# Order of TensorE's work in a graph kernel's last pass: one pair of stages per block in place of two, and three mask pairs of sixteen made by ScalarE

## The chip, the cores and the metric

The kernel runs on one core of a Trainium2 chip. The metric is the device time of one execution in microseconds (us), taken as the median over runs. The engines are TensorE (PE in the profile, with its weight loads as PEld), VectorE (DVE), ScalarE (ACT), GpSimd (POOL) and SyncE (SP, whose queue here issues the loads of the matrix).

## The reference

`x` is 4096 x 64, `adj` is 4096 x 4096 with few entries, none of them negative in these inputs (a diagonal that is always there, and about 0.1% beside it). Four graph layers follow one another, each on `h = relu(layernorm(x))`, each added to `x`:

```
x = x + (1 - 0.1 * h - 0.01 * sum(h * (adj @ h), axis=1))
x = x + (adj @ h) @ weight
x = x + adj @ (h @ W) + b
# last layer, A = adj without its diagonal:
support = [(A > 0) @ h, (A < 0) @ h]
edge_output = gru(support, h)
att = softmax over each row of: e_plus where A > 0, e_minus where A < 0, -9e15 elsewhere
      # e_plus, e_minus = leaky_relu of one number per row, from (A > 0) @ hw and (A < 0) @ hw
node_output = gru((att * A) @ hw, h)
x = x + diag(adj) * edge_output + diag(adj) * node_output
```

Since e_plus is one number per row, the last layer needs of the matrix only the plain product `A @ h`, the mask product `(A > 0) @ h` and counts. The kernel has a second version of its last pass for matrices with negative entries; a flag worked out on the chip selects it, and with these inputs it does not run.

## The kernel before

The matrix, transposed, is cut into 8 blocks of 512 output rows, each block into 4 units of 2 MB (8 chunks of 128 x 512, fp32). SP's queue loads units into a ring of 6 slots, and the matrix is gone through three times (`pass0`, `pass1`, `pass2` of the TensorE program; the change is in the third only). In each pass the units stream through TensorE as the moving operand. A load into a slot waits until the unit that lay there has been used: in the last pass until its four mask pairs have been multiplied (`pairs_used`, L304).

In the last pass TensorE does for each unit `plain_products` (L508: 8 products with the fp32 rows `H3`, 64 columns each, which the profile shows as two records each; even and odd chunks go to the two halves of the array) and `mask_products` (L524: 8 products with `H3HL`, 128 columns, fp32r, one record each, whose moving operand is the mask tile `pos`). A *pair* is two chunks of one unit: one mask instruction makes both mask tiles, a block has sixteen pairs, and `pos` has room for six (POS = 12 tiles). Pair m can be made once pair m - 6 has been used. In the kernel before every pair is made on VectorE, by `mask` (L986):

```
dve.tensor_scalar(pos[:, at_:at_ + 2, :], ring[:, slot, q:q + 2, :], 0.0, None, ALU.is_gt).then_inc(masked, 1)
```

The order on TensorE in blocks 0 to 6 is written out by hand (L535 on): plain products of two units, mask products of the same two, plain products of the other two, a wait for `t_ready` of the block before, four small products that transpose the block's rows (`turn_h3`), mask products of the other two, then `hidden_gates`, `attended_gates`, `gates_above`. The last block has an order of its own (`last_block`), which the change leaves alone.

Beside that, for the block before: VectorE does the small steps of the attention and the two gated cells (`d1` to `d6`), ScalarE their exponential and tanh (`a1` to `a4`) and a bias (`put_bias`). For the block in hand: after its last plain product ScalarE copies the half sums across partitions (`save_a`), VectorE adds them (`fold_rows`), which `attended_gates` waits for; ScalarE copies the transposed rows (`save_hT`); after the last mask product ScalarE copies (`save_p`) and VectorE adds (`fold_masks`), which `gates_above` waits for. Each engine does its instructions in order, so a step that waits holds up what stands behind it. GpSimd clears the diagonal in the one unit of each block that has it, after that unit has landed, and stores results.

Of the kernel before, what the change touches and what calls it, by code (L numbers as in the profile page):

```python
# [12 lines left out]
ACT = mybir.ActivationFunctionType  # L13
# [10 lines left out]
IT = 4  # L24
BLK = IT * P
UC = 8
# [12 lines left out]
POS = 12  # L39
LATE = (5, 4)  # L40
PUT_OFF = (5, 2)
WAKE = 14

TAIL_AT = {2: 2, 3: 3}

# [44 lines left out]
def gnn_stack(nc, x, at, weights, biases, out):  # L90
# [24 lines left out]
    with ExitStack() as ctx:  # L115
# [3 lines left out]
        def sem(name):  # L119
            return ctx.enter_context(nc.semaphore(name))  # L120
# [81 lines left out]
        prod_made = sem("prod_made")  # L202
        prod_taken = sem("prod_taken")
        masked = sem("masked")
        sums_a = sem("sums_a")
        half_saved = sem("half_saved")
        gates_copied = sem("gates_copied")
# [55 lines left out]

        def diag_unit(b):
            return b // 2

        def first_tail(p):
            return PS[:, 7 - p, 0:IT * D].rearrange("p (t d) -> p t d", d=D)
# [75 lines left out]
        def _(pe):  # L344
# [133 lines left out]
            def turn_h3(b, bank):  # L478
                for it in range(IT):
                    half = slice(D * (it % 2), D * (it % 2) + D)  # L480
                    ins = pe.matmul(PS[half, bank, it // 2 * P:(it // 2 + 1) * P], H3[:, b * IT + it, :], ident[:],
                                    start=True, stop=True)
                ins.then_inc(hT_made, 1)
# [40 lines left out]
            def mask_products(k):  # L524
                u = uses[2 * PER + k][2]
                j = k % UN
                for q in range(UC):
                    if q % 2 == 0:
                        pe.wait_ge(masked, (k * UC + q) // 2 + 1)
                    ins = pe.matmul(PS[:, ACC_P, :], H3HL[:, u * UC + q, :], pos[:, (k * UC + q) % POS, :],  # L530
                                    start=j == 0 and q == 0, stop=j == UN - 1 and q == UC - 1)
                    if q % 2 == 1:
                        ins.then_inc(pairs_used, 1)

            def pass2():  # L535
                pe.wait_ge(rows_ready, 2 * NB - 1)
                for b in range(NB - 1):
                    k = b * UN
                    plain_products(k)
                    plain_products(k + 1)  # L540
                    mask_products(k)
                    mask_products(k + 1)
                    plain_products(k + 2)
                    if b == 0:
                        pe.wait_ge(rows_ready, 2 * NB)
                    plain_products(k + 3)
                    if b > 0:
                        pe.wait_ge(t_ready, b)
                    else:
                        open_banks(4, 8)  # L550
                    turn_h3(b, 0)
                    mask_products(k + 2)
                    mask_products(k + 3)
                    hidden_gates(b)
                    attended_gates(b)
                    gates_above(b)
                last_block(NB - 1)
# [99 lines left out]
        def _(act):  # L657
# [47 lines left out]
            def save_hT(b, bank):  # L705
                act.wait_ge(hT_made, b + 1)
                nc.scalar.copy(hT[:], PS[:, bank, 0:IT // 2 * P].rearrange("p (k n) -> p k n", n=P)).then_inc(hT_saved, 1)

            def a1(v, G, n):
                act.wait_ge(v_ready, v + 1)  # L710
                nc.scalar.activation(E[:, 0:n, :], V[:, 0:n, :], ACT.Exp)
                nc.scalar.activation(TH[:, 0, 0:n, :], G[:, :, E_RZ:E_RZ + 2 * D], ACT.Tanh, scale=0.5).then_inc(e_ready, 1)
# [44 lines left out]
            def save_p(b):  # L757
                act.wait_ge(pairs_used, (b + 1) * UN * UC // 2)
                cross(1, ACC_P, masks_crossed)

            def pass2():
                for b in range(NB):
                    if b > 0:
                        a1(b - 1, G4, IT)
                        a2(b - 1, U4, IT)
                        a3(b - 1, IT)
                        a4(b - 1, IT)
                    put_bias(b, G4, IT)
                    if b < NB - 1:
                        save_a(b)  # L770
                    else:
                        nc.scalar.copy(T1[:, :, 2 * D:G3], b_in_sb.rearrange("p (o d) -> p o d", o=1).to_broadcast([P, IT, D]))
                        save_half(0)
                    save_hT(b, 0)
                    save_p(b)
                a1(NB - 1, G4, IT)
                copy_gates()
                act.wait_ge(edge_pn_ready, 1)
                nc.scalar.activation(last[:, 0, 2], last[:, 0, 1], ACT.Tanh).then_inc(edge_n_ready, 1)
                a3_half(0)  # L780
                save_half(1)
                a4_half(0)
                a3_half(1)
                a4_half(1)
# [45 lines left out]
        def _(dve):  # L830
# [155 lines left out]
            def mask(m):  # L986

                k, q = divmod(2 * m, UC)
                n = 2 * PER + k
                _, b, u, slot = uses[n]  # L990
                if q == 0:
                    wait_unit(dve, n)
                    if u == diag_unit(b):
                        dve.wait_ge(diag_cleared, b + 1)
                if 2 * m >= POS:
                    dve.wait_ge(pairs_used, m + 1 - POS // 2)
                at_ = 2 * m % POS
                dve.tensor_scalar(pos[:, at_:at_ + 2, :], ring[:, slot, q:q + 2, :], 0.0, None, ALU.is_gt).then_inc(masked, 1)  # L998
# [14 lines left out]
            def d1(v, t, G, n):  # L1013
                dve.wait_ge(tail_ready, 2 * NB + v + 1)
                ev = G[:, :, SCORE:SCORE + 2]
                dve.tensor_scalar(V[:, 0:n, 0:2], ev, ALPHA, None, ALU.mult)
                dve.drain()
                dve.tensor_tensor(V[:, 0:n, 0:2], V[:, 0:n, 0:2], ev, ALU.max)
                dve.drain()
                dve.tensor_tensor(V[:, 0:n, 0:2], V[:, 0:n, 0:2], pen[:, t, :], ALU.add)  # L1020
                dve.memset(V[:, 0:n, 2:3], NEG_INF)
                dve.drain()
                dve.tensor_reduce(sm[:, 0, 0:n], V[:, 0:n, :], AX_X, ALU.max)
                dve.drain()
                dve.tensor_tensor(V[:, 0:n, :], V[:, 0:n, :], last_dim(sm[:, 0, 0:n], n, 3), ALU.subtract).then_inc(v_ready, 1)
# [103 lines left out]
            def pass2():  # L1129
                def masks(b, lo, hi):  # L1130
                    for m in range(b * UN * UC // 2 + lo, min(b * UN * UC // 2 + hi, PER * UC // 2)):
                        mask(m)

                masks(0, 0, 6)
                tail2(NB - 1)
                for b in range(NB - 1):
                    t = slice((b - 1) * IT, b * IT)
                    if b > 0:
                        d1(b - 1, t, G4, IT)
                        d2(b - 1, t, IT)  # L1140
                        d3(b - 1, G4, IT, False)
                        d4(b - 1, G4, IT)
                    masks(b, 6, 8)
                    if b > 0:
                        d5(b - 1, t, IT)
                        d6(t, IT)
                    masks(b, 8, 14)
                    fold_rows(b)
                    masks(b, 14, 19)
                    fold_masks(b)  # L1150
                    masks(b, 19, 22)
                b, t = NB - 1, slice((NB - 2) * IT, (NB - 1) * IT)
                d1(b - 1, t, G4, IT)
                d2(b - 1, t, IT)
                masks(b, 6, 8)
                d3(b - 1, G4, IT, False)
                d4(b - 1, G4, IT)
                masks(b, 8, 15)
                d5(b - 1, t, IT)
                masks(b, 15, 16)  # L1160
                d6_sums(IT)
                fold_masks(b)
                d6_result(t, IT)
                v, t = NB - 1, slice((NB - 1) * IT, NB * IT)
                every = slice(0, IT)
                half_diagonal(t)
                d1(v, t, G4, IT)
                d2(v, t, IT)
                dve.wait_ge(gates_copied, 1)
                last_edge(t)  # L1170
                add_h(0, every)
                node_half(0)
                candidates_half(0)
                add_h(1, HALVES[0])
                dve.wait_ge(edge_n_ready, 1)
                add_n(0, every)
                node_half(1)
                finish_half(0)
                candidates_half(1)
                add_h(1, HALVES[1])  # L1180
                finish_half(1)
# [130 lines left out]
```

## Time and profile before

| | us |
|---|---|
| median of 3 runs | 579.2 (578.73 to 579.44) |
| the profiled execution | 578.81 |
| its span, first to last instruction | 576.8 |
| last pass, first plain product to the end | 362.4 to 576.8 |
| blocks 1 to 6 of it | 390.80 to 540.89 |
| TensorE busy | 563.1 (98%) |
| VectorE busy | 395.8 (69%) |
| ScalarE busy | 222.7 (39%) |

Times in the views count from the span's first instruction. A busy share is an average over the whole program; the matmuls are pipelined, so a record's own length (for instance 0.39 us) is longer than the distance between the starts of two neighbours.

### The profile page before, as it was taken

To read this page: it belongs to the slowest core of one execution; us is meant where nothing else is said; L and a number is where in the kernel's file an instruction comes from. 1 tells how busy PE (TensorE), PEld (TensorE's weight loads), DVE (VectorE), ACT (ScalarE), POOL (GpSimd) and SP (SyncE) were. 2 spreads that over 40 slices of the span, in tenths; PEclk is the share of its full clock that TensorE was granted. 3 is DMA by queue.
4 is the path that set the end of the run, shared out by engine and by line. 5 is a ranking of instruction groups with operands and counts; after the bars stand their busy time and mean duration, and the time that the engine had idled before them with its cause. 6 is when DMAs were issued, how large, how long until landed. Compare 5 with 4: busy or idle time off the path is not lost.

```text
span 576.8 us, 6805 instructions
## 1 busy us (share of the span) xinstructions
PE 563.1 (98%) x2424; PEld 255.6 (44%) x2424; DVE 395.8 (69%) x795; ACT 222.7 (39%) x348; POOL 16.6 (3%) x47
## 2 busy tenths in 40 slices
PE   8999999999999999999999999999999999999994
PEld 2335334444344443344335433444545555454762
DVE  5799998992769553759873033637876878777786
ACT  5899777600183820538500000023132231312331
POOL 0000000000000000000000000000020101010100
PEclk9999999999999999999999999999999999999997
DMA  8999897989996007999999992186979779798200
GB/s 308 425 397 408 372 374 280 380 336 425 430 431 259 0 2 312 430 428 427 416 366 428 431 427 124 24 348 280 393 312 395 306 305 369 312 383 327 94 10 10
DMA packets 14118, 180.01 MB, mean 312 GB/s; under 512 B 1664, under 2 KB 1792, under 8 KB 3584
## 3 DMA queue, kind: packets, MB, share of 16 engines
q1 hardware_dynamic: 13680, 178.48, 76.3%
q0 software_dynamic: 400, 1.05, 0.5%
q8 instruction: 20, 0.33, 0.2%
q14 instruction: 18, 0.15, 0.1%
HBM read 178.48 MB, written 1.05 MB: 311 GB/s over the span
## 4 chain that ended last, share of the span: by engine, by line
PE 79%; DVE 12%; ACT 5%; DVEq 2%; issue 1%; DMA 0%; POOL 0%
PE PS L396 28%; PE PS L517 17%; PE PS L459 15%; PE PS L530 10%; DVE tally L897 6%; ACT H_buf L672 3%; PE PS L388 2%; PE PS L490 2%; PE PS L357 1%; PE PS L570 1%; PE PS L360 1%; PE PS L497 1%; PE PS L505 1%; DVE tally L895 1%; DVEq L893 1%
## 5 line engine op out<-in xcount | busy, mean ns | idle before, releaser
L396 PE MATMUL PS<-ring,H_buf 128*128 128x512 f32 x448 | 195.3, 594 | 0.0
L897 DVE SCALAR_TENSOR_TENSOR tally<-ring,tally 128x2048 bf16<-128x2048 f32 x56 | 128.4, 2293 | 5.5 <-issue 1.3
L396 PEld LDWEIGHTS PS<-ring,H_buf 128*128 128x128 f32 x448 | 84.2, 190 | 105.6 <-issue 105.5
L684 ACT ACTIVATE pos<-ring 128x2048 fp32r<-128x2048 f32 x64 | 122.3, 1911 | 5.8 <-DMA ring<-in_at 0.7
L517 PE MATMUL PS<-ring,H_buf 128*64 128x512 f32 x448 | 99.4, 595 | 0.6 <-issue 0.6
L998 DVE TENSOR_SCALAR pos<-ring 128x1024 fp32r<-128x1024 f32 x128 | 80.1, 688 | 6.3 <-issue 3.8
L459 PE MATMUL PS<-ring,H_buf 128*64 128x512 f32 x384 | 84.4, 594 | 0.0
L530 PE MATMUL PS<-pos,H3HL 128*128 128x512 f32 x256 | 63.8, 400 | 0.7 <-DVE pos L998 0.6
L517 PEld LDWEIGHTS PS<-ring,H_buf 128*64 128x64 f32 x448 | 30.9, 137 | 60.6 <-issue 60.6
L530 PEld LDWEIGHTS PS<-pos,H3HL 128*128 128x128 f32 x256 | 46.6, 188 | 18.6 <-issue 7.4
L459 PEld LDWEIGHTS PS<-ring,H_buf 128*64 128x64 f32 x384 | 26.8, 137 | 52.3 <-issue 52.0
L660 ACT ACTIVATE st<-st,eps_sb 128x4 f32<-128x4 f32 x16 | 4.8, 297 | 102.3 <-DVE st L846 102.3
L941 DVE TENSOR_TENSOR X<-X,PS 128x256 f32<-128x256 f32 x8 | 3.4, 421 | 57.8 <-PE PS L357 37.1
L692 ACT COPY saved<-PS 128x512 f32<-128x512 f32 x15 | 8.7, 580 | 84.3 <-PE PS L396 48.8
L733 ACT COPY saved<-PS 64x256 f32<-64x256 f32 x15 | 5.5, 369 | 70.9 <-PE PS L517 45.3
L412 PE MATMUL PS<-ring,H_buf 128*64 128x512 f32 x128 | 29.0, 598 | 1.8 <-DMA ring<-in_at 1.7
L388 PE MATMUL PS<-ring,H_buf 128*64 128x512 f32 x128 | 28.3, 595 | 0.0
L325 POOL TENSOR_SCALAR_AFFINE_SELECT ring<-ring 128x128 f32<-128x128 f32 x32 | 9.8, 338 | 515.9 <-PE PS L459 348.9
L672 ACT ACTIVATE H_buf<-X,work 128x64 f32<-128x64 f32 x64 | 22.1, 427 | 4.2 <-DVE work L881 4.2
L926 DVE TENSOR_TENSOR X<-X,PS 128x256 f32<-128x256 f32 x8 | 3.3, 416 | 27.2 <-PE PS L360 23.0
L1001 DVE TENSOR_TENSOR saved<-PS,saved 64x256 f32<-64x256 f32 x15 | 6.3, 417 | 22.5 <-ACT saved L734 22.5
L702 ACT COPY PS<-W 128x1800 f32<-128x1800 f32 x8 | 13.2, 1655 | 14.0 <-PE PS L475 14.0
(140 smaller groups left out, 388.3 us busy)
## 6 DMA issues: line engine op xcount, KB each, us to landing
ring<-in_at SPq DMA_DIRECT2D x82, 2048.0 KB, 11.2
ring<-in_at SPq DMA_DIRECT2D x8, 512.0 KB, 8.3
W<-in_weights SPq DMA_DIRECT2D x1, 1012.0 KB, 21.8
out<-X POOLq DMA_DIRECT2D x7, 128.0 KB, 4.2
X<-in_x SPq DMA_DIRECT2D x2, 256.0 KB, 3.2
X<-in_x SPq DMA_DIRECT2D x1, 512.0 KB, 11.7
T<-in_biases SPq DMA_DIRECT2D x1, 225.0 KB, 22.9
out<-X POOLq DMA_DIRECT2D x2, 64.0 KB, 1.9
```

The source lines that it names most:

```text
L388: ins = pe.matmul(PS[half, bank, :], rows[:, u * UC + q, :], ring[:, slot, q, :], start=first and q < 2, stop=last and q >= UC - 2)
L396: ins = pe.matmul(PS[:, bank, :], H_buf[:, u * UC + q, (0, D)[k - 1]:(2 * D, 3 * D)[k - 1]], ring[:, slot, q, :], start=first and q == 0, ...
L412: ins = pe.matmul(PS[half, layer, :], (H0, H1)[layer][:, c, :], ring[:, slot, q, :], start=u == 0 and q < 2, stop=u == UN - 1 and q >= UC - 2)
L459: ins = pe.matmul(PS[half, 4 + i % 2, :], H2[:, c, :], ring[:, slot, q, :], start=j == 0 and q < 2, stop=j == UN - 1 and q >= UC - 2)
L490: pe.matmul(G4[:, it, 0:HID], hT[half, it // 2, :], whid_sb[half, :], start=False, stop=False, skip_group_check=True)
L517: ins = pe.matmul(PS[half, ACC_A, :], H3[:, u * UC + q, :], ring[:, slot, q, :], start=j == 0 and q < 2, stop=j == UN - 1 and q >= UC - 2)
L530: ins = pe.matmul(PS[:, ACC_P, :], H3HL[:, u * UC + q, :], pos[:, (k * UC + q) % POS, :], start=j == 0 and q == 0, stop=j == UN - 1 and q ...
L672: nc.scalar.activation((H0, H1)[layer][:, u * UC + q, :], X[:, u * UC + q, :], ACT.Relu, bias=group_st[:, n, q, 6:7], scale=group_st[:, n, ...
L684: nc.scalar.activation(pos[:, 0:4, :], ring[:, uses[n][3], h * 4:h * 4 + 4, :], ACT.Sign, accum_out=sgn_col[:, at_ + h:at_ + h + 1]).then_ ...
L702: nc.scalar.copy(G[:, :, 0:GATES], gbias_sb.rearrange("p (o g) -> p o g", o=1).to_broadcast([P, n, GATES]))\
L897: ins = dve.scalar_tensor_tensor(tally4[:], A, 0.0, tally4[:], ALU.is_gt, ALU.add)
L998: dve.tensor_scalar(pos[:, at_:at_ + 2, :], ring[:, slot, q:q + 2, :], 0.0, None, ALU.is_gt).then_inc(masked, 1)
```

## The change

Three things change in the last pass. In blocks 1 to 6 TensorE does the plain products of all four units, the transposing products, and then the mask products of all four; block 0 keeps its order, but its wait for the last normalised rows stands one unit earlier. Of each block's sixteen pairs in blocks 1 to 6, pairs 8, 11 and 14 are made on ScalarE, with `Sign` in place of a comparison (the entries are not negative), between `save_hT` and `save_p`; they count on a semaphore of their own. And VectorE's order follows: it ends a block with four pairs of the next one made instead of six, makes pairs 4 and 5 while it waits within `d1` to `d3`, and pairs 6 on only after `fold_rows`.

```
+ACT_PAIRS = (8, 11, 14)
...
         masked = sem("masked")
+        masked_by_act = sem("masked_by_act")
...
+        pairs_by_act = [b * UN * UC // 2 + m for b in range(1, NB - 1) for m in ACT_PAIRS]
+        def wait_mask(eng, m):
+            made = sum(n <= m for n in pairs_by_act)
+            if m in pairs_by_act:
+                eng.wait_ge(masked_by_act, made)
+            else:
+                eng.wait_ge(masked, m + 1 - made)
...
                 j = k % UN
                 for q in range(UC):
                     if q % 2 == 0:
-                        pe.wait_ge(masked, (k * UC + q) // 2 + 1)
+                        wait_mask(pe, (k * UC + q) // 2)
                     ins = pe.matmul(PS[:, ACC_P, :], H3HL[:, u * UC + q, :], pos[:, (k * UC + q) % POS, :],
                                     start=j == 0 and q == 0, stop=j == UN - 1 and q == UC - 1)
                     if q % 2 == 1:
...
                     k = b * UN
                     plain_products(k)
                     plain_products(k + 1)
-                    mask_products(k)
-                    mask_products(k + 1)
+                    if b == 0:
+                        mask_products(k)
+                        mask_products(k + 1)
+                        pe.wait_ge(rows_ready, 2 * NB)
                     plain_products(k + 2)
-                    if b == 0:
-                        pe.wait_ge(rows_ready, 2 * NB)
                     plain_products(k + 3)
                     if b > 0:
                         pe.wait_ge(t_ready, b)
                     else:
                         open_banks(4, 8)
                     turn_h3(b, 0)
+                    if b > 0:
+                        mask_products(k)
+                        mask_products(k + 1)
                     mask_products(k + 2)
                     mask_products(k + 3)
                     hidden_gates(b)
...
                 act.wait_ge(hT_made, b + 1)
                 nc.scalar.copy(hT[:], PS[:, bank, 0:IT // 2 * P].rearrange("p (k n) -> p k n", n=P)).then_inc(hT_saved, 1)
+            def mask(m):
+                k, q = divmod(2 * m, UC)
+                n = 2 * PER + k
+                _, b, u, slot = uses[n]
+                wait_unit(act, n)
+                if u == diag_unit(b):
+                    act.wait_ge(diag_cleared, b + 1)
+                act.wait_ge(pairs_used, m + 1 - POS // 2)
+                at_ = 2 * m % POS
+                nc.scalar.activation(pos[:, at_:at_ + 2, :], ring[:, slot, q:q + 2, :], ACT.Sign).then_inc(masked_by_act, 1)
...
                         nc.scalar.copy(T1[:, :, 2 * D:G3], b_in_sb.rearrange("p (o d) -> p o d", o=1).to_broadcast([P, IT, D]))
                     save_hT(b, 0)
+                    for m in pairs_by_act:
+                        if m // (UN * UC // 2) == b:
+                            mask(m)
                     save_p(b)
...
             def pass2():
                 def masks(b, lo, hi):
                     for m in range(b * UN * UC // 2 + lo, min(b * UN * UC // 2 + hi, PER * UC // 2)):
-                        mask(m)
+                        if m not in pairs_by_act:
+                            mask(m)
                 masks(0, 0, 6)
                 tail2(NB - 1)
-                for b in range(NB - 1):
+                masks(0, 6, 14)
+                fold_rows(0)
+                masks(0, 14, 19)
+                fold_masks(0)
+                masks(0, 19, 20)
+                for b in range(1, NB - 1):
                     t = slice((b - 1) * IT, b * IT)
-                    if b > 0:
-                        d1(b - 1, t, G4, IT)
-                        d2(b - 1, t, IT)
-                        d3(b - 1, G4, IT, False)
-                        d4(b - 1, G4, IT)
-                    masks(b, 6, 8)
-                    if b > 0:
-                        d5(b - 1, t, IT)
-                        d6(t, IT)
-                    masks(b, 8, 14)
+                    d1(b - 1, t, G4, IT)
+                    masks(b, 4, 5)
+                    d2(b - 1, t, IT)
+                    masks(b, 5, 6)
+                    d3(b - 1, G4, IT, False)
+                    d4(b - 1, G4, IT)
+                    d5(b - 1, t, IT)
+                    d6(t, IT)
                     fold_rows(b)
-                    masks(b, 14, 19)
+                    masks(b, 6, 18)
                     fold_masks(b)
-                    masks(b, 19, 22)
+                    masks(b, 18, 20)
                 b, t = NB - 1, slice((NB - 2) * IT, (NB - 1) * IT)
                 d1(b - 1, t, G4, IT)
+                masks(b, 4, 5)
                 d2(b - 1, t, IT)
-                masks(b, 6, 8)
+                masks(b, 5, 8)
                 d3(b - 1, G4, IT, False)
                 d4(b - 1, G4, IT)
                 masks(b, 8, 15)
```

## Rows read from the trace of the kernel before

**Rows 1.** The page: the span, and TensorE's busy time.

```profile
span 576.8 us, 6805 instructions
...
PE 563.1 (98%) x2424; PEld 255.6 (44%) x2424; DVE 395.8 (69%) x795; ACT 222.7 (39%) x348; POOL 16.6 (3%) x47
```

**Rows 2.** Busy time by stretches: block 2, clock, DMA share, GB/s.

```profile
415.82:440.83 25.01, 25.01 (x130) 12.83 (x132) 19.30 (x46) 6.72 (x14) 3.41 (x5) 1.00 0.86 341
```

**Rows 3.** The chain that ended last, through block 2: start, us, what.

```profile
415.82 7.02 PE PS L517 x32
422.84 3.85 PE PS L530 x16
426.69 7.02 PE PS L517 x32
433.71 0.44 PE PS L481 x8
434.14 3.89 PE PS L530 x16
438.04 1.49 PE PS L490 x8
439.53 0.65 PE PS L505 x8
440.18 0.66 PE PS L497 x8
```

**Rows 4.** The same chain in the second pass: 64 products without a switch.

```profile
276.98 13.88 PE PS L459 x64
```

**Rows 5.** TensorE's timeline inside block 2's first mask stage, from 424.1.

```profile
423.80 2.89 PE L530 MATMUL PS<-pos,H3HL 128*128 128x512 f32 x12
```

**Rows 6.** The same stage, its last four records alone.

```profile
425.62 1.07 PE L530 MATMUL PS<-pos,H3HL 128*128 128x512 f32 x4
```

**Rows 7.** TensorE's timeline, end of block 0's second mask stage, idle before.

```profile
386.58 1.33 PE L530 MATMUL PS<-pos,H3HL 128*128 128x512 f32 x4 [0.60 <-DVE pos L998]
```

**Rows 8.** VectorE's timeline, end of block 2: start, us, instruction, idle before.

```profile
434.53 0.42 DVE L1001 TENSOR_TENSOR saved<-PS,saved 64x256 f32<-64x256 f32 x1 [1.69 <-ACT saved L734]
...
435.42 3.10 DVE L998 TENSOR_SCALAR pos<-ring 128x1024 fp32r<-128x1024 f32 x5
```

**Rows 9.** ScalarE's timeline, end of block 2.

```profile
433.75 0.37 ACT L733 COPY saved<-PS 64x256 f32<-64x256 f32 x1 [7.62 <-PE PS L517]
...
434.52 0.37 ACT L707 COPY hT<-PS 128x256 f32<-128x256 f32 x1
438.07 0.37 ACT L733 COPY saved<-PS 64x256 f32<-64x256 f32 x1 [3.17 <-PE PS L530]
```

**Rows 10.** Groups of ScalarE, whole run: count, busy us, mean ns, idle before.

```profile
L684 ACT ACTIVATE pos<-ring 128x2048 fp32r<-128x2048 f32 x64 | 122.3, 1911 | 5.8 <-DMA ring<-in_at 0.7
...
L801 ACT ACT_TABLE_LOAD x1 | 1.3, 1283 | 0.8 <-PEq L1302 0.8
...
L690 ACT COPY saved<-PS 128x1024 f32<-128x1024 f32 x1 | 1.0, 993 | 0.0
```

**Rows 11.** ScalarE's timeline, end of block 0: the second of two table loads.

```profile
388.72 1.28 ACT L711 ACT_TABLE_LOAD   x1
392.96 0.21 ACT L711 ACTIVATE E<-V 128x12 f32<-128x12 f32 x1 [2.96 <-DVE V L1025]
```

**Rows 12.** The queue of SP, from 526.5: the issue of one unit's load.

```profile
526.77 0.33 SPq L309 DMA_DIRECT2D ring<-in_at  x1
```

**Rows 13.** GpSimd's timeline: it clears the diagonal in that unit, once landed.

```profile
538.65 1.02 POOL L325 TENSOR_SCALAR_AFFINE_SELECT ring<-ring 128x128 f32<-128x128 f32 x4 [23.56 <-DMA ring<-in_at]
```

**Rows 14.** VectorE in block 7: the first pairs it makes there.

```profile
545.19 1.29 DVE L998 TENSOR_SCALAR pos<-ring 128x1024 fp32r<-128x1024 f32 x2 [0.66 <-PE PS L530]
```

**Rows 15.** VectorE in block 0: the last normalised rows.

```profile
369.65 0.42 DVE L950 TENSOR_TENSOR H3HL<-H_buf,H3HL 128x256 fp32r<-128x256 f32 x1
```

**Rows 16.** TensorE in block 0: its second plain stage.

```profile
374.49 7.09 PE L517 MATMUL PS<-ring,H_buf 128*64 128x512 f32 x32
```

## The prediction, made before the result was known

> **What bounds the kernel now.** I read the page first, for the engine that is busiest: TensorE, all but 2% of the span [rows 1]. A busy share says little of matmuls that overlap, so the second view is the busy time by stretches: in block 2 of the last pass TensorE is busy in all of 25.01 us at a granted clock of 1.00 (2.4 GHz), VectorE in 19.30 and ScalarE in 6.72 [rows 2]; the five other blocks from 1 to 6 look the same. The third is the chain that ended last: from block 1 to block 6 it never leaves TensorE, and its pieces are the stages of the hand-written order, a plain stage (7.02), a mask stage (3.85), a plain stage (7.02), the transposing products (0.44), a mask stage (3.89) and three short stages (1.49, 0.65, 0.66) [rows 3]. They add up to 25.02, the period. So in these blocks work taken off VectorE is worth nothing by itself, and only what shortens TensorE's own sequence counts.
>
> The change takes no matmul away. But the order of stages has a price. In the chain of the second pass 64 products of the plain stage's form (128 rows, 64 columns, 512 wide) run without a switch in 13.88 [rows 4], where two plain stages of 32 take 14.04 [rows 3]. In a mask stage the last twelve records take 2.89 and the last four 1.07, so eight more cost 1.82, or 0.2275 each [rows 5, 6]; sixteen at that pace are 3.64, and the stage takes 3.85 or 3.89 [rows 3]. Each switch thus costs 0.15 to 0.25 us over the steady pace, and the new order has one plain-to-mask and one mask-to-plain switch less per block.
>
> **The change, part by part.**
> *Plain products of four units together.* They follow the short stages as before: 13.88 in place of 14.04 [rows 3, 4], 0.16 less.
> *Mask products of four units together.* They stand behind the transposing products, as the 3.89 stage does now. That stage with sixteen records more at 0.2275 is 3.89 + 3.64 = 7.53, where the two now take 7.74 [rows 3, 5, 6]: 0.21 less. The trace shows no mask stage over 16 records, so this has bounds: nothing at all is saved if the pace falls back with each unit; and if the steady pace were that of the 64 plain records, 13.88/64 = 0.217 [rows 4], the sum would be 3.89 + 3.47 = 7.36, or 0.38 less. I take 0.21, the row of the same operation.
> The period becomes 13.88 + 0.44 + 7.53 + 1.49 + 0.65 + 0.66 = 24.65, 0.37 less; six blocks give 2.2 us.
>
> *VectorE and the first mask pairs.* This is where a gain could be lost: pairs 0 to 5 are ready ahead, but pair 6 now comes only after `fold_rows`. That step waits for ScalarE's copies of the half sums; today it begins with VectorE idle for 1.69, and the mask behind it starts at 435.42, 1.28 after the mask stage's start at 434.14 [rows 3, 8]. The plain products' end, which starts this chain, keeps its distance from the stage. Five masks take 3.10, 0.62 each [rows 8], so pair 6 is ready 1.9 after the stage's start, pair 7 at 2.5, 9 at 3.1, 12 at 4.4, 15 at 5.6. TensorE goes through the first eight pairs in 3.89, 0.486 each [rows 3], and then 0.455: it wants pair 6 at 2.9, 7 at 3.4, 9 at 4.4, 12 at 5.7, 15 at 7.1. The least margin is 0.9 and it grows. Without it a late pair costs its lateness and a new start of the stage: in block 0 one idle of 0.60 is followed by four records in 1.33 where four take 1.07 [rows 6, 7], 0.26 more. Queued behind these masks are `fold_masks` and through it `gates_above`; pairs 0 and 1 of the next block, ahead of it, are made by 6.9, before the stage's end at 7.53.
>
> *ScalarE's three pairs.* They stand behind the copy of the transposed rows, which ends at 434.89, 0.75 after the stage's start [rows 3, 9]. A Sign of 1024 columns is not in the trace: its bounds are the 0.99 of a copy of 1024 columns and the 1.91 of a Sign of 2048 [rows 10]. I take 1.0, since a copy has the width. Pair 8 needs pair 2 used (1.5), so it is ready at 2.6 and wanted at 3.9; pair 11 at 4.0 against 5.3; pair 14 at 5.4 against 6.6. Behind them stands `save_p`, which waits for the stage's end at 7.53; today ScalarE is idle for 3.17 there [rows 9], which is the cover. At 1.91 the cover is gone: pair 11 would come 0.2 late and pair 14 0.3 late, with two restarts 1.0 us per block.
>
> *Moved waits.* The wait for the last normalised rows in block 0 comes one unit earlier, ahead of the stage at 374.49; the rows are complete at 370.07 [rows 15, 16]: nothing, with 4.4 to spare. `t_ready` is asked for 13.88 after the block's start in place of 17.89. ScalarE, which makes it, had done that and the bias behind it 7.62 before 433.75, or 10.3 after the block's start [rows 3, 9]: nothing, with 3.6 to spare.
>
> *Loads.* A block's first unit gives its slot back after four pairs of the long stage, at 13.88 + 0.44 + 4 x 0.486 = 16.3, and its second at 18.2; today at 7.02 + 1.93 = 8.9 and 10.9 [rows 3]. The loads into these slots are the next block's third and fourth unit. The row of such a fourth unit shows 11.9 from issue to first use on GpSimd [rows 12, 13], so it would be there at 30.1 and cleared (1.02) at 31.1; it is wanted at 24.65 + 10.4 = 35.1. The load in front of it has the same distance. Nothing, with 4 us to spare.
>
> *The last block.* VectorE makes two pairs more in it (4 and 5) and one less just before it, 0.62 in all. Today it stands idle for 0.66 before pair 6, until TensorE has used pair 0 [rows 14]; that hides it, and what follows keeps its time. If not, up to 0.62 goes onto the end, because the last steps run on VectorE.
>
> **The sum.** 2.2 less: the profiled execution's 578.81 becomes 576.6 (span 576.8 to 574.6), and the median, 0.4 above that execution, 579.2 becomes 577.0. A measurement of this kernel can tell about 0.2%, 1.2 us, from no change. By the bounds of the two stages the saving lies between 0.16 and 0.54 per block, 1.0 to 3.2 in all.
>
> **Rivals.**
> *A mask pair comes late (slower).* If VectorE reaches pair 6 more than 0.9 later than the sum has it, because it hangs behind `fold_rows`, every block pays the excess and 0.26. From 0.11 of excess the gain of 0.37 is used up; at 0.5 it is 0.76 per block, 0.39 x 6 = 2.3 over before, 581.5. For it: the fold is a hard gate, with ScalarE's two copies in front of it. Against: three rows give its time, and the margin grows along the stage. 7%.
> *ScalarE's Sign is as dear as its upper bound (slower).* 1.0 per block lost against 0.37 gained: 583. Against: the longest Sign row has twice the columns. 2%.
> *The switches cost nothing that is saved (same).* If the slow first records belong to each unit's new weights, not to the switch, under 0.2 per block is left, 578.0 to 579.2. Against: the steady pace is reached within a stage that spans two units [rows 5, 6]. 8%.
> *Loads late (slower).* From 4 us of extra delay in the landing; each us then costs one per block. 1%: 580 or more.
> *Masks at the plain pace (faster still).* 0.54 per block, 576.0. Against: the last twelve records show 0.2275 steadily. 3%.
>
> The Trainium skill, "TensorE: Matmul & The Clock Gate", section "Back-to-back issue gap", has such a rule: 512 columns at the full clock start about 215.7 ns apart. By it sixteen masks more take 3.45, and the sum is 3.4 less, 575.8. The trace differs by 12 ns per mask record [rows 5, 6], which is why that rival has so little.
>
> *A change of ScalarE's function table (slower).* Sign has so far run beside Sqrt; Exp and Tanh have a load of their own. Were Sign not in their set, each block would have two loads of 1.28. The one for Exp ran 2.96 ahead of its operation, in a wait [rows 11], so it is hidden; the one for Sign would move pair 8 from 2.6 to 0.75 + 1.28 + 1.0 = 3.0, still ahead of 3.9. So it costs nothing by the row; a bad case that puts pair 8 behind 3.9 by 0.5 gives 0.76 per block again, 581.5. Against it: between the load at the start and the one at 388.72, Sqrt, Sign and copies alternate without another [rows 10, 11]. 1%.
>
> The Trainium skill, "ScalarE: Activation LUTs", section "What ACT_TABLE_LOAD costs", adds a drain to each switch, 2.66 in all; by that price pair 8 would be ready at 4.4 and late by 0.5, the bad case just named. The trace has the 1.28 of the load, and no row of it holds the drain.
>
> **How the numbers follow.** The forecast has 78%, the others 7, 2, 8, 1, 3 and 1. The predicted time is 577.0. The range goes from 575.9, just under the faster rival, to 578.6, half way into the case where little is saved; it leaves out the slower cases (11%) and half of that one. Faster: the forecast and the masks at the plain pace, 81%; same: 9%, with a rival that costs just what is gained; slower: 10%.
>
> **What would show it.** The period of blocks 2 to 6 in the chain is 24.6 to 24.7; a plain stage of 64 records takes 13.9 and a mask stage of 32 takes 7.5, with steady starts 0.2275 apart and no idle time in it. ScalarE's Sign takes about 1.0 and no table load stands in blocks 1 to 6. VectorE idles 2 to 3 us before `fold_rows`: eight pairs (5.0) no longer stand ahead of it, two (1.2) do that fall into waits, and the fold comes 4.0 earlier. The end, from the last block's start on, keeps its 35.9 us. The prediction is wrong if TensorE's timeline breaks the mask stage at pairs 6 to 8, if the long stage shows a second slow start in its middle, or if block 7 gets longer.

## The result, and the profile after

The changed kernel takes 576.85 us in the median of six runs (576.22 to 577.22), beside 579.23 for the kernel before; the ratio is 0.9958, with a 95% interval of 0.9945 to 0.9971. That is 2.4 us faster, where 577.0 was forecast.

The page after, its span and its line of engines, answers to [rows 1]. VectorE has 10.4 us less to do, ScalarE 19.1 more; TensorE is still busy for 98% of a shorter span.

```profile
span 574.4 us, 6818 instructions
...
PE 560.8 (98%) x2424; PEld 256.9 (45%) x2424; DVE 385.4 (67%) x777; ACT 241.8 (42%) x366; POOL 15.4 (3%) x47
```

The chain that ended last, through block 2 of the changed kernel and to the start of block 7 (start, us, what), answers to [rows 3]. The four long pieces of a block have become two.

```profile
415.39 13.88 PE PS L529 x64
429.27 0.44 PE PS L493 x8
429.71 7.48 PE PS L542 x32
437.19 1.49 PE PS L502 x8
438.68 0.65 PE PS L517 x8
439.33 0.66 PE PS L509 x8
439.99 13.88 PE PS L529 x64
...
538.38 3.60 PE PS L585 x32
```

The period is 439.99 - 415.39 = 24.60, where it was 25.02. The plain products take 13.88 in place of 7.02 + 7.02, the mask products 7.48 in place of 3.85 + 3.89, and every other piece has kept its length: 0.16 and 0.26 less. Block 1 starts at 390.77 (390.80 before) and block 7 at 538.38 (540.89 before), so the six blocks give 2.48 us. From block 7 on the span has 36.0 us left, where it had 35.9: nothing was given back there.

TensorE's timeline inside block 2's mask stage, once from 432 on and once from 435.5 on, answers to [rows 5, 6].

```profile
431.81 5.38 PE L542 MATMUL PS<-pos,H3HL 128*128 128x512 f32 x23
```
```profile
435.21 1.98 PE L542 MATMUL PS<-pos,H3HL 128*128 128x512 f32 x8
```

Fifteen records more cost 3.40: 0.227 each, with no idle time and no slow start at a unit's border. VectorE's timeline at the same place answers to [rows 8], ScalarE's to [rows 9].

```profile
430.09 0.42 DVE L1031 TENSOR_TENSOR saved<-PS,saved 64x256 f32<-64x256 f32 x1 [2.60 <-ACT saved L761]
430.52 0.43 DVE L1032 TENSOR_TENSOR saved<-PS,saved 64x256 f32<-64x256 f32 x1
430.98 5.51 DVE L1028 TENSOR_SCALAR pos<-ring 128x1024 fp32r<-128x1024 f32 x9
```
```profile
430.08 0.37 ACT L722 COPY hT<-PS 128x256 f32<-128x256 f32 x1
431.39 1.06 ACT L734 ACTIVATE pos<-ring 128x1024 fp32r<-128x1024 f32 x1 [0.94 <-PE PS L542]
432.75 1.06 ACT L734 ACTIVATE pos<-ring 128x1024 fp32r<-128x1024 f32 x1 [0.29 <-PE PS L542]
434.11 1.06 ACT L734 ACTIVATE pos<-ring 128x1024 fp32r<-128x1024 f32 x1 [0.30 <-PE PS L542]
437.23 0.37 ACT L760 COPY saved<-PS 64x256 f32<-64x256 f32 x1 [2.05 <-PE PS L542]
```

VectorE waits 2.60 for the crossed sums and then makes its masks without a pause, from 1.27 after the stage's start. Each Sign on ScalarE waits until TensorE has freed its two tiles, and the last of them is done at 435.17, 5.5 after the stage's start and 2.0 before the stage ends.

### The profile page after: what moved, and what is told of

The parts are those of the page before. It is cut to its first block, busy times and chain, and to the rows that moved or that the text cites. A ratio compares the mean times of both kernels' runs of the same rounds, so it can differ in the third digit from the quotient of the medians.

```text
span 574.4 us, 6818 instructions
## 1 busy us (share of the span) xinstructions
PE 560.8 (98%) x2424; PEld 256.9 (45%) x2424; DVE 385.4 (67%) x777; ACT 241.8 (42%) x366; POOL 15.4 (3%) x47
## 4 chain that ended last, share of the span: by engine, by line
PE 79%; DVE 12%; ACT 2%; DMA 2%; DVEq 2%; issue 1%; SPq 1%; POOL 0%
PE PS L408 28%; PE PS L529 17%; PE PS L471 15%; PE PS L542 10%; DVE tally L927 6%; PE PS L400 2%; DMA X<-in_x 2%; PE PS L502 2%; ACT H_buf L687 1%; PE PS L369 1%; PE PS L585 1%; PE PS L372 1%; SPq L304 1%; PE PS L509 1%; PE PS L517 1%
## 5 line engine op out<-in xcount | busy, mean ns | idle before, releaser
L1028 DVE TENSOR_SCALAR pos<-ring 128x1024 fp32r<-128x1024 f32 x110 | 69.6, 690 | 6.5 <-issue 4.1
L542 PE MATMUL PS<-pos,H3HL 128*128 128x512 f32 x256 | 61.8, 396 | 0.7 <-DVE pos L1028 0.6
L734 ACT ACTIVATE pos<-ring 128x1024 fp32r<-128x1024 f32 x18 | 19.2, 1065 | 9.2 <-PE PS L542 9.2
## 6 DMA issues: line engine op xcount, KB each, us to landing
X<-in_x SPq DMA_DIRECT2D x1, 512.0 KB, 10.9
```

The costliest lines, as they stand in the source:

```text
L734: nc.scalar.activation(pos[:, at_:at_ + 2, :], ring[:, slot, q:q + 2, :], ACT.Sign).then_inc(masked_by_act, 1)
```

## The experiments

Each was timed against the kernel before in runs of its own; ratios are to that kernel, whose median there was 578.89 for *One pair on ScalarE* and *The last block too*, and 578.65 for the other four.

**The order alone.** All pairs go back to VectorE; the stages stay in the new order.

```
-ACT_PAIRS = (8, 11, 14)
+ACT_PAIRS = ()
```

> The new order of stages with all sixteen pairs made on VectorE again. If only the saved switches count and VectorE keeps up, it is as fast as the changed kernel: 576.8, ratio to before 0.996. By the working of the prediction VectorE does not keep up without ScalarE: ten pairs of 0.62 from 1.3 after the mask stage's start give pair 12 at 5.6, where it is wanted at 5.7 less what the weight load runs ahead, and pair 15 at 7.4 where 7.1 is wanted. The stage then ends some 0.6 to 0.7 later than 7.5 in each of six blocks: 3.6 to 4.2 more, 580.4 to 581.0, ratio 1.002 to 1.003. If the gain came from relief of VectorE and not from the order, the result is that of before, 579.2, with no late pair in TensorE's timeline.

Measured: 580.56, ratio 1.0035 (1.0023 to 1.0047), slower than before. The chain through block 2, and in a second view who waited for whom from 415 to 440:

```profile
415.43 13.88 PE PS L529 x64
429.31 0.44 PE PS L493 x8
429.75 8.18 PE PS L542 x32
```
```profile
PEld PS L542 <- DVE pos L1028: 1.5, 5, 0.3
```

The plain stage has its gain; the mask stage takes 8.18, 0.70 more than with ScalarE's help, or 4.2 in six blocks. TensorE's weight loads wait five times for VectorE's mask tiles; the same view of the changed kernel has no such row. So the order by itself is a loss. The pairs that come late are the last ones, as expected for this kernel: VectorE's pace falls behind, and not the fold ahead of its masks.

**ScalarE's pairs alone.** TensorE's order is that of before; ScalarE makes the same three pairs, two of them ahead of its copies of the half sums. VectorE leaves them out, and they are counted as in the change; those lines are not shown.

```
...
                     put_bias(b, G4, IT)
+                    early = [m for m in pairs_by_act if m // (UN * UC // 2) == b]
+                    for m in early[0:2]:
+                        mask(m)
                     if b < NB - 1:
                         save_a(b)
...
                     save_hT(b, 0)
+                    for m in early[2:]:
+                        mask(m)
                     save_p(b)
```

> The old order of stages on TensorE, with pairs 8, 11 and 14 of blocks 1 to 6 made on ScalarE (8 and 11 ahead of its copies of the half sums, 14 behind the copy of the transposed rows). If the gain is that of the switches, nothing changes: the period of the blocks stays 25.0 and the time 579.2, ratio 0.999 to 1.001, although VectorE has 1.9 us less to do in each block. If the gain came from taking work off VectorE, the time falls towards 576.8, ratio 0.996.

Measured: 578.74, ratio 1.0002 (0.9993 to 1.0011). The stretch of block 2, as in [rows 2]:

```profile
415.82:440.83 25.01, 25.01 (x132) 12.82 (x130) 17.65 (x43) 9.73 (x17) 3.13 (x5) 1.00 0.87 342
```

VectorE is busy for 17.65 where it was 19.30. The chain gives the period, from the start of block 2 to that of block 3:

```profile
415.83 7.02 PE PS L529 x32
...
440.85 7.02 PE PS L529 x32
```

It is 25.02, the same to the hundredth. In the old order, work off VectorE is worth nothing.

**More switches.** The kernel before, with the stages of blocks 1 to 6 cut to one unit each:

```
-                    plain_products(k)
-                    plain_products(k + 1)
-                    mask_products(k)
-                    mask_products(k + 1)
-                    plain_products(k + 2)
                     if b == 0:
+                        plain_products(k)
+                        plain_products(k + 1)
+                        mask_products(k)
+                        mask_products(k + 1)
+                        plain_products(k + 2)
                         pe.wait_ge(rows_ready, 2 * NB)
+                    else:
+                        for j in range(UN - 1):
+                            plain_products(k + j)
+                            mask_products(k + j)
                     plain_products(k + 3)
...
                     turn_h3(b, 0)
-                    mask_products(k + 2)
+                    if b == 0:
+                        mask_products(k + 2)
                     mask_products(k + 3)
...
-                    masks(b, 8, 14)
+                    cut = 16 if b > 0 else 14
+                    masks(b, 8, cut)
                     fold_rows(b)
-                    masks(b, 14, 19)
+                    masks(b, cut, 19)
```

> The kernel before with more switches: in blocks 1 to 6 plain and mask products alternate unit by unit, three times, then the plain products of the fourth unit, the transposing products and its mask products; VectorE makes pairs 14 and 15 ahead of the fold of the half sums, so that they are not late for the short last stage. That adds two plain-to-mask and two mask-to-plain switches per block. At 0.37 for one of each it is 0.74 more per block, the period 25.75, and 4.5 in all: 583.7, ratio 1.0077. If the slow first records belong to each unit's weights and not to the switch, nothing is added: 579.2, ratio 1.000.

Measured: 584.47, ratio 1.0103 (1.0087 to 1.0118), 5.8 slower. The chain through one block:

```profile
442.25 3.58 PE PS L517 x16
445.83 2.04 PE PS L530 x8
447.87 3.58 PE PS L517 x16
451.45 2.04 PE PS L530 x8
453.49 3.58 PE PS L517 x16
457.07 2.04 PE PS L530 x8
459.11 3.58 PE PS L517 x16
462.69 0.44 PE PS L481 x8
463.13 2.07 PE PS L530 x8
465.20 1.49 PE PS L490 x8
466.69 0.65 PE PS L505 x8
467.34 0.84 PE PS L497 x8
```

The plain pieces add up to 14.32 (14.04 before), the mask pieces to 8.19 (7.74), so the two added pairs of switches cost 0.28 + 0.45 = 0.73, or 0.365 for a pair: close to the 0.37 of the prediction. The units and their weights are the same as before, so the slow first records go with the switch and not with each unit's weights. The rest of the period's 25.93 is in `gates_above` (0.84 for 0.66): behind the short last mask stage VectorE comes late to its second fold. VectorE's timeline there, with the three masks for the next block ahead of the fold's two additions:

```profile
464.41 1.90 DVE L1003 TENSOR_SCALAR pos<-ring 128x1024 fp32r<-128x1024 f32 x3
466.34 0.42 DVE L1006 TENSOR_TENSOR saved<-PS,saved 64x256 f32<-64x256 f32 x1
466.77 0.43 DVE L1007 TENSOR_TENSOR saved<-PS,saved 64x256 f32<-64x256 f32 x1
```

ScalarE's copies for this fold are done at 465.99, the masks at 466.31. The fold ends at 467.20, and the first product of `gates_above` starts at 467.25. That wait had not been expected, and makes 1.1 of the 5.8.

**One pair on ScalarE.**

```
-ACT_PAIRS = (8, 11, 14)
+ACT_PAIRS = (11,)
```

> The changed kernel with one pair per block (11) on ScalarE in place of three. On VectorE's pace of 0.61 per mask from 1.3 after the mask stage's start, pair 12 is ready at 5.0 (wanted 5.7), 14 at 6.2 (6.6) and 15 at 6.8 (7.1, less what the weight load runs ahead). If the stage is lost only where a pair comes late, this is as fast as the changed kernel or up to 0.2 per block slower: ratio to before 0.996 to 0.998, with the mask stage at 7.5 to 7.7. If relief of VectorE counts by itself, a third of the relief gives a third of the way from the kernel with no pair on ScalarE (1.0035) to the changed one (0.9958): 1.001.

Measured: 577.32, ratio 0.9976 (0.9965 to 0.9987). The mask stage of block 2 in the chain:

```profile
430.03 7.58 PE PS L542 x32
```

With none, one and three pairs on ScalarE the stage takes 8.18, 7.58 and 7.48. A third of the help removes 0.60 of the 0.70: what counts is whether a pair comes late, not how much work VectorE has. The stage explains 0.6 of this kernel's distance to the changed one; the rest of it (a ratio of 0.9976 beside 0.9958) lies within both intervals.

**Banks opened early.** The changed kernel with one call moved in block 0:

```
                         pe.wait_ge(rows_ready, 2 * NB)
+                        open_banks(4, 8)
                     plain_products(k + 2)
...
-                    else:
-                        open_banks(4, 8)
                     turn_h3(b, 0)
```

> The changed kernel with the four small products that open the gate banks in block 0 (0.88) moved ahead of that block's second half of plain products. ScalarE's bias copy (1.66) then lies under those products and not between them and the copies of the half sums, so VectorE's fold is done some 2.5 earlier and pair 14 of block 0 is no longer late. The idle time before the last four mask records of block 0 (0.60 to 0.77) and their restart go, 1.0 to 1.1 in all: 575.8, ratio to before 0.994. If the stall only moves to another wait in block 0, the time stays at 576.8, ratio 0.996.

Measured: 575.04, ratio 0.9938 (0.9924 to 0.9951). TensorE's timeline in block 0, first of the changed kernel and then of this one:

```profile
382.93 3.02 PE L542 MATMUL PS<-pos,H3HL 128*128 128x512 f32 x12
386.55 1.33 PE L542 MATMUL PS<-pos,H3HL 128*128 128x512 f32 x4 [0.60 <-DVE pos L1028]
```
```profile
382.61 3.93 PE L542 MATMUL PS<-pos,H3HL 128*128 128x512 f32 x16
```

The stage's 4.95 (386.55 + 1.33 - 382.93) becomes 3.93. The stall of [rows 7] came from the order of three engines: ScalarE's bias copy waited for the banks, its copies of the half sums stood behind it, VectorE's fold behind those, and pair 14 behind the fold. It did not come back elsewhere: block 1 starts at 389.33, where it started at 390.77.

**The last block too.** On top of that, two pairs of block 7 on ScalarE:

```
+        pairs_by_act += [(NB - 1) * UN * UC // 2 + m for m in (13, 15)]
```

> The kernel with the banks opened early, and in the last block pairs 13 and 15 made on ScalarE behind the copy of the transposed rows. There VectorE's masks end the second mask stage: it takes 4.3 where the first takes 3.85. With two masks (1.2) off VectorE the stage falls to 3.9 and the end comes 0.4 to 0.5 earlier: ratio to before 0.9930 in place of 0.9938, which is at the edge of what the times can tell, so the stage's length in the trace decides. If the end hangs on VectorE's other steps, the stage gets shorter and the end does not move.

Measured: 574.41, ratio 0.9929 (0.9916 to 0.9941), the fastest of all. TensorE's timeline in block 7, of the kernel with the banks opened early and of this one:

```profile
548.36 4.37 PE L542 MATMUL PS<-pos,H3HL 128*128 128x512 f32 x16
```
```profile
548.33 3.96 PE L543 MATMUL PS<-pos,H3HL 128*128 128x512 f32 x16
```

The stage loses 0.41 as expected. Block 7 starts at 536.93 and 536.90, its last store is issued at 569.52 and 569.09, and the spans end at 573.0 and 572.2: the stage explains 0.4 of this, and the rest lies behind the issue of that store, where no run tells why. The difference of the two medians is within the intervals of their ratios, so that the end moves is shown by these two traces only.

## Why the prediction was right, and which sizes it missed

*TensorE's sequence sets the period.* Right: the chain is on TensorE alone again, and the second experiment takes 1.65 per block off VectorE for nothing.

*Plain products together, 0.16.* Right to the hundredth: 13.88.

*Mask products together, 0.21.* The step was right and its size a little low: 0.26. The pace within the stage is 0.227 (forecast 0.2275), which makes 3.89 + 16 x 0.227 = 7.52; the stage takes 7.48, so its first records after the transposing products are some 0.04 faster than they were in the stage of 16. Why, no run here tells. Six blocks make 2.5 of it in place of 2.2; that the median came out at 576.85 and not at 576.7 is within its own spread.

The rule of the Trainium skill, "TensorE: Matmul & The Clock Gate", section "Wait — 56ns, not 53.3ns?", by which products of 512 columns follow one another at 215.7 ns at the full clock, would have made it 575.8. Here the mask records stand 227 ns apart also in a stage twice as long, at a granted clock of 1.00 (2.4 GHz), and the measurement decides.

*VectorE and the first pairs.* Right: the masks start 1.27 after the stage's start (forecast 1.28) at 0.61 each, and none is late. The rival in which pair 6 comes late behind the fold did not occur. Late pairs were seen in the kernel with no pair on ScalarE, at the other end of the stage: 0.70 per block lost, against 0.42 gained. The range expected for that kernel, 580.4 to 581.0, contains its 580.56. VectorE's idle time ahead of the fold is 2.60 (forecast 2 to 3).

*ScalarE's three pairs.* Mis-sized slightly: a Sign of 1024 columns takes 1.06, not 1.0. The last is done 5.5 after the stage's start (forecast 5.4), with the cover of 3.17 shrunk to 2.05. The upper bound of 1.91 was far from it.

*Table loads.* None stands in blocks 1 to 6 of the changed kernel; the one at the end of block 0 is there as in [rows 11] (ScalarE's timeline below), and Sign runs beside Exp and Tanh without another. So nothing here prices a switch with its drain, as the Trainium skill does in "ScalarE: Activation LUTs", section "What ACT_TABLE_LOAD costs".

```profile
388.68 1.28 ACT L738 ACT_TABLE_LOAD   x1
```

*Moved waits and loads.* Right: TensorE waits for neither. For the loads, SP's queue and GpSimd's timeline show one unit's issue and first use, as in [rows 12, 13].

```profile
507.39 0.33 SPq L321 DMA_DIRECT2D ring<-in_at  x1
```
```profile
518.28 1.20 POOL L337 TENSOR_SCALAR_AFFINE_SELECT ring<-ring 128x128 f32<-128x128 f32 x4 [27.50 <-DMA ring<-in_at]
```

It is 10.9 from issue to first use, and the unit is the fourth of the block that starts at 513.78: wanted at 513.78 + 10.4 = 524.2, cleared at 519.5.

*The last block.* Right: it keeps its time, 36.0 for 35.9. Before pair 6 VectorE still waits for TensorE, 0.65 where it was 0.66 [rows 14].

```profile
542.68 1.39 DVE L1028 TENSOR_SCALAR pos<-ring 128x1024 fp32r<-128x1024 f32 x2 [0.65 <-PE PS L542]
```

Not tried: loads so late that they would be waited for, and one direction of the switch without the other.

## What to carry to other kernels

Where one engine is busy without a gap, look for the price of changing from one kind of its work to the other: compare a stage with the same stage cut in two, and the difference is what an order with fewer switches gives back. An order that is better for that engine can starve it elsewhere, so work out for each tile when it is ready and when it is wanted; here the order was a loss of 0.35% without, and a gain of 0.42% with, three pairs of sixteen made on an engine that had time to spare. What the helper needs is to be on time, not to take much: one pair of sixteen recovered most of what the mask stage had lost (0.60 of 0.70).

## What the runs showed of the hardware

A switch has a price where only the shape changes in which TensorE's array is used, and the kind of numbers stays. TensorE's timeline in the kernel before shows the same eight small products of 128 x 128 weights (L357), in fp32 like their neighbours, once between products of 64 columns and once between products of 128:

```profile
290.27 0.59 PE L459 MATMUL PS<-ring,H_buf 128*64 128x512 f32 x1
290.80 1.10 PE L357 MATMUL PS<-W,saved 128*128 128x64 f32 x8
291.83 0.65 PE L459 MATMUL PS<-ring,H_buf 128*64 128x512 f32 x2
```
```profile
250.27 0.59 PE L396 MATMUL PS<-ring,H_buf 128*128 128x512 f32 x1
250.70 1.00 PE L357 MATMUL PS<-W,saved 128*128 128x64 f32 x8
251.54 0.65 PE L396 MATMUL PS<-ring,H_buf 128*128 128x512 f32 x1
```

From the start of the large product ahead to the start of the one behind it is 1.56 (291.83 - 290.27) with a switch on either side, and 1.27 (251.54 - 250.27) with none: 0.29 for the two. Three other places between 64-column products, from 232.25, 350.30 and 364.28, show the 1.56 again within 0.01. From 64-column fp32 to 128-column fp32r products and back it is 0.365 for the two. The granted clock is 1.00 (2.4 GHz) in all these places. So most of the price goes with the shape; whether the kind of numbers makes the rest is not shown. The Trainium skill, "TensorEngine Tiling (Array Packing)", section "Key Properties", says that a change of tiling mode drains the TensorE. These rows agree in that such a change has a price; that a drain makes it, no row shows by itself. Mask products cut into halves of 64 columns, which would do without the switch, were not tried.

Once a mask pair is late, TensorE goes on at the pace of the engine that makes the pairs. The end of the mask stage in block 2 of the kernel without ScalarE's help, from two starting points:

```profile
435.39 2.54 PE L542 MATMUL PS<-pos,H3HL 128*128 128x512 f32 x8
```
```profile
436.59 1.33 PE L542 MATMUL PS<-pos,H3HL 128*128 128x512 f32 x4
```

Four records more cost 1.21, so a pair takes 0.605 in place of 0.454, and VectorE needs 0.61 for a mask.
